# Scores by token in the head, tokens 128 to a tile in order of time, and the closing sums on VectorE

## The edit

- A tile now holds 128 tokens in order of time; `x`, the normalised rows, `g` and the output are moved in runs of 512 bytes, and transposes and output products are without a stride.
- The gate scores come straight by token: a product of the bias row over the whole half, then for each tile a product with the transposed tokens as weights. The padded gate weights, the copy of the scores and their transposes are gone.
- The tiles of the normalisation are dealt out anew: GpSimd 12 (16 before), VectorE 10 (8), ScalarE 10 (8); GpSimd's come before the decay series, and ScalarE's order of copies is another. The split of the second bias moves from VectorE to GpSimd.
- The load of W2 is issued after the stores of the normalised rows. TensorE runs ten projections before the inversion, not eight, and fetches its first registers before the first transpose of gathered rows; it waits for W2 later.
- All eight closing sums are on VectorE.

```diff
-INV_AFTER = 2 * NBB
+TANH_AFTER = 2 * NBB
+INV_AFTER = TANH_AFTER + 2
...
+POOL_TILES = [(0, 1)] * NBB + [(0,)] * NBB
+DVE_TILES = [(3,)] * 2 + [()] * 2 + [(1, 3)] * NBB
+ACT_TILES = [(2,)] * 2 + [(2, 3)] * 2 + [(2,)] * NBB
...
-        x_v = x.rearrange("b (c p j) d -> p (b c) j d", p=P, j=TPB)
-        out_v = out.rearrange("b (c p j) d -> p (b c) j d", p=P, j=TPB)
-        xn_v = xn_rows.rearrange("(c p j) d -> p c j d", p=P, j=TPB)
-        g_v = g_rows[0:TOK, :].rearrange("(c p j) d -> p c j d", p=P, j=TPB)
-        every = lambda a, j: a.rearrange("p (q j) -> p j q", j=TPB)[:, j, :]
+        x_v = x.rearrange("b (n p) d -> p (b n) d", p=P)
+        out_v = out.rearrange("b (n p) d -> p (b n) d", p=P)
+        xn_v = xn_rows.rearrange("(n p) d -> p n d", p=P)
+        g_v = g_rows[0:TOK, :].rearrange("(n p) d -> p n d", p=P)
...
# SyncE
             sp.dma_start(w1[:, :, :], W1.rearrange("e d h -> d e h")).then_inc(ld_w1, 16)
+            for b in range(BATCH):
...
+                sp.dma_start(xn_v[:, b * HALF:(b + 1) * HALF, :],
+                             xn_sb[:, b * HALF:(b + 1) * HALF, :]).then_inc(xn_stored, 16)
+
             sp.dma_start(w2[:, :, :], W2.rearrange("e (c p) d -> p (e c) d", p=P)).then_inc(ld_w2, 16)
...
# GpSimd
-            pool.wait_ge(ld_small, 16 * 2)
-            g.tensor_copy(wgpad[:, :, 0:E], wg[:, :].unsqueeze(1).to_broadcast([P, TPB, E])).then_inc(wg_ready, 1)
+            for k in range(NB):
+                if k % NBB == 0:
+                    pool.wait_ge(ln_ready, k // NBB + 1)
+                for j in POOL_TILES[k]:
+                    n = k * TPB + j
+                    g.tensor_scalar(xn_sb[:, n, :], x_sb[:, n, :], rstd[:, n:n + 1], nbias[:, n:n + 1],
+                                    ALU.mult, ALU.add).then_inc(xn_pool, 1)
 
             pool.wait_ge(dec_ready, 1)
...
-            for c in POOL_SUMS:
-                cols = slice(c * TPB, (c + 1) * TPB)
-                pool.wait_ge(prod_ready, c + 1)
-                g.tensor_tensor(g_sb[:, cols, :], g_sb[:, cols, :], x_sb[:, cols, :], ALU.add).then_inc(out_pool, 1)
...
# VectorE
-            finish_stats(1, go_on=normalise_first_half)
+            finish_stats(1, go_on=lambda: None)
...
-            split_bias()
             pick_experts(0)
...
-                if c and c - 1 not in POOL_SUMS:
+                if c:
...
# ScalarE
             for k in range(NBB):
                 normalise(k)
+            deviation(1)
             copy_xnT(0)
-            deviation(1)
             copy_xnT(1)
+            normalise(4)
+            normalise(5)
+            copy_xnT(2)
+            normalise(6)
+            normalise(7)
+            copy_xnT(3)
             act.wait_ge(ld_small, 16 * 2)
             mix_here(0)
-            copy_xnT(2)
             mix_here(1)
-            copy_xnT(3)
-            for k in range(NBB, NB):
-                normalise(k)
-            act.wait_ge(ld_bg, 16 * TPB)
-            copy_logits(0)
             copy_xnT(4)
+            copy_xnT(5)
             mix_here(2)
-            copy_xnT(5)
             copy_xnT(6)
+            copy_xnT(7)
             mix_here(3)
-            copy_xnT(7)
             mix_here(4)
-            copy_logits(1)
...
# TensorE
-                    last = t.transpose(every(psT[k % 2][:, :], j), xn_sb[:, k * TPB + j, :], ident[:, :])
+                    last = t.transpose(psT[k % 2][:, j * P:(j + 1) * P], xn_sb[:, k * TPB + j, :], ident[:, :])
...
-                if k == 0:
-                    pe.wait_ge(wg_ready, 1)
+                if j == 0:
+                    pe.wait_ge(ld_small, 16 * 2)
+                    pe.wait_ge(ld_bg, 16)
+                    t.matmul(psB[h][:, 0:HN * E], all_on[0:1, 0:P],
+                             bg_row[:, :].unsqueeze(1).to_broadcast([1, HN, E]), start=True, stop=False)
                 pe.wait_ge(xnT_ready, k + 1)
-                last = t.matmul(psL[h][:, :], wgpad[:, :, :].rearrange("p j c -> p (j c)")[:, j * P:(j + 1) * P],
-                                xnT[:, h, 1 + j * BLK:1 + (j + 1) * BLK], start=j == 0, stop=j == NBB - 1)
+                for i in range(TPB):
+                    n = j * TPB + i
+                    last = t.matmul(psB[h][:, n * E:(n + 1) * E], xnT[:, h, 1 + n * P:1 + (n + 1) * P],
+                                    wg[:, :], start=False, stop=n == HN - 1)
...
-            def logits_by_token(h):
...
-                    last = t.transpose(psB[h][:, i * P:(i + 1) * P], every(lgT[:, h, :], i), ident[:, :])
...
-                    last = t.matmul(S_BANK[q][:, j * P:(j + 1) * P], every(rw[q], j), wT[:, 3, :],
+                    last = t.matmul(S_BANK[q][:, j * P:(j + 1) * P], rw[q][:, j * P:(j + 1) * P], wT[:, 3, :],
                                     start=True, stop=True)
...
-            transpose_rows(0)
             pe.wait_ge(experts_ready, 1)
-            pe.wait_ge(bias_ready, 1)
-            pe.wait_ge(sel_ready, 3)
-            pe.wait_ge(ld_w2, 16)
             experts.fetch_for(0)
             pe.wait_ge(held_ready, 1)
             held.fetch_for(0)
+            transpose_rows(0)
+            pe.wait_ge(bias_ready, 1)
+            pe.wait_ge(sel_ready, 3)
...
                 if n == LAG:
                     pe.wait_ge(idx_ready, 1)
+                    pe.wait_ge(ld_w2, 16)
```

More of the change, by code:

```diff
@@ L31 @@
 LAG = 2
-POOL_SUMS = (1, 3, 5)
 DEEP = LAG + 1
@@ L45 @@
 SPARE = NS * P
-XLOADS = NB
+XLOADS = 8
 STAT = 6
@@ L61, with tiles_upto @@
 BK = 3 * BQ
+def tiles_upto(tiles, k):
+    return sum(len(tiles[m]) for m in range(k + 1))
 class Steps:
@@ L130, in mixture_kernel @@
         w2 = sb("w2", [P, E * HC, P])
+        w2_e = w2[:, :, :].rearrange("p (e c) d -> p e (c d)", c=HC)
         wnat = sb("wnat", [P, 4, P])
@@ L133, in mixture_kernel @@
         wg = sb("wg", [P, E])
-        wgpad = sb("wgpad", [P, TPB, P + 32])
-        bgp = sb("bgp", [P, 1])
-        lgT = sb("lgT", [P, BATCH, BLK])
+        bg_row = sb("bg_row", [1, E])
+        tabs = sb("tabs", [P, BATCH * BLK])
         b1_nat = sb("b1_nat", [BQ, P])
@@ L143, in mixture_kernel @@
         b1T = sb("b1T", [P, BQ])
+        b1T_e = b1T[:, :].rearrange("p (e c) -> p e c", c=HC)
         tmix = sb("tmix", [P, 1])
@@ L208, in mixture_kernel @@
         sidx = sb("sidx", [P, NS], I32)
-        lgT_f = lgT[:, :, :].rearrange("p b t -> p (b t)")
-        ecmp, match, rcmp = (lgT_f[:, m * NS * E:m * NS * E + n * E].rearrange("p (n e) -> p n e", e=E)
+        ecmp, match, rcmp = (tabs[:, m * NS * E:m * NS * E + n * E].rearrange("p (n e) -> p n e", e=E)
                              for m, n in enumerate((NS, NS, NT)))
@@ L236, in mixture_kernel @@
         psK = [psY, psH0, psH1]
-        psL = [psH0, psH1]
         psB = [psG, psS]
@@ L272, in mixture_kernel @@
         xm_ready = sem("xm_ready")
-        wg_ready = sem("wg_ready")
         ld_bg = sem("ld_bg")
-        logits_ps = sem("logits_ps")
-        lg_ready = sem("lg_ready")
         eps_ready = sem("eps_ready")
@@ L308, in mixture_kernel @@
         out_dve = sem("out_dve")
-        out_pool = sem("out_pool")
         stored = sem("stored")
@@ L331, in _ @@
             for j in range(XLOADS):
-                sp.dma_start(x_sb[:, j * TPB:(j + 1) * TPB, :], x_v[:, j, :, :]).then_inc(ld_x[j], 16)
+                tiles = slice(j * NT // XLOADS, (j + 1) * NT // XLOADS)
+                sp.dma_start(x_sb[:, tiles, :], x_v[:, tiles, :]).then_inc(ld_x[j], 16)
             for t, w in enumerate((Wk, Wv, Wr, Wo)):
@@ L335, in _ @@
             sp.wait_ge(bias_clear, 1)
-            for j in range(TPB):
-                sp.dma_start(bgp[j * 32:j * 32 + E, :], bg.rearrange("(e o) -> e o", o=1)).then_inc(ld_bg, 16)
+            sp.dma_start(bg_row[:, :], bg.rearrange("(o e) -> o e", o=1)).then_inc(ld_bg, 16)
             sp.dma_start(b1_nat[:, :], b1.rearrange("e (c h) -> (e c) h", h=P)).then_inc(ld_bias, 16)
@@ L344, in _ @@
             sp.dma_start(w1[:, :, :], W1.rearrange("e d h -> d e h")).then_inc(ld_w1, 16)
-            sp.dma_start(w2[:, :, :], W2.rearrange("e (c p) d -> p (e c) d", p=P)).then_inc(ld_w2, 16)
[L347 to L353, removed]
+            for b in range(BATCH):
+                sp.wait_ge(xn_pool, tiles_upto(POOL_TILES, (b + 1) * NBB - 1))
+                sp.wait_ge(xn_dve, tiles_upto(DVE_TILES, (b + 1) * NBB - 1))
+                sp.wait_ge(xn_act, tiles_upto(ACT_TILES, (b + 1) * NBB - 1))
+                sp.dma_start(xn_v[:, b * HALF:(b + 1) * HALF, :],
+                             xn_sb[:, b * HALF:(b + 1) * HALF, :]).then_inc(xn_stored, 16)
+            sp.dma_start(w2[:, :, :], W2.rearrange("e (c p) d -> p (e c) d", p=P)).then_inc(ld_w2, 16)
             sp.wait_ge(experts_ready, 1)
@@ L369, in _ @@
                 tiles = slice(c * TPB, (c + 1) * TPB)
-                sp.dma_start(g_sb[:, tiles, :], g_v[:, c, :, :]).then_inc(g_loaded[c], 16)
+                sp.dma_start(g_sb[:, tiles, :], g_v[:, tiles, :]).then_inc(g_loaded[c], 16)
```

(78 more changed lines are left out.)

## The program it belongs to

```python
xn = _layernorm(x, axis=-1)
# attention: xm mixes a token with the one before it
xm = xn * time_mix + xs * (1.0 - time_mix)
k = jnp.exp(jnp.minimum(xm @ Wk.T, K_CLAMP)); v = xm @ Wv.T; r = xm @ Wr.T
wkv, sum_k = einsum(Wm, k * v), einsum(Wm, k) + K_EPS   # Wm: decay by lag, per head
s = (jax.nn.sigmoid(r) * wkv / sum_k) @ Wo.T
# experts
top1 = jnp.argmax(xn @ Wg + bg, axis=-1)
h = jax.nn.relu(xn @ W1[e] + b1[e]); y = h @ W2[e] + b2[e]  # e = top1 of the token
x = x + s * jax.nn.silu(y)
```

## Where the time went without the edit

| | before |
|---|---|
| median of 3 runs | 157.26 us |
| the profiled execution | 157.07 us |
| its span in the profile | 155.0 us |
| mean granted TensorE clock | 0.976 |
| busy: TensorE / VectorE / ScalarE / GpSimd | 142.4 / 122.9 / 102.5 / 101.2 us |
| chain that ended last, by engine | PE 76%, DMA 6%, POOL 5%, DVE 5% |
| its largest lines | L1064 24% and L1047 23% (the two expert layers), L1079 10% (output product), L989 9% (projections) |
| load of one 256 KB block of x / of g, issue to landing | 5.9 us / 4.5 us |
| DMA moved | 27.96 MB in 15808 packets |

### Profiler output for the unedited kernel

The page is one execution under the profiler, slowest core; times in us unless marked ns, Lnnn a source line. Parts: engine busy times, 40 slices in busy tenths (PEclk is TensorE's granted clock), DMA queues, the critical chain, the costliest instruction groups (busy, mean ns, idle before and its releaser), DMA issues.

```text
span 155.0 us, 3350 instructions
## 1 busy us (share of the span) xinstructions
PE 142.4 (92%) x954; PEld 115.1 (74%) x954; DVE 122.9 (79%) x262; ACT 102.5 (66%) x295; POOL 101.2 (65%) x149
## 2 busy tenths in 40 slices
PE   7994989999759999999999999999999999999950
PEld 2441554544245878878889999999999999999950
DVE  0589898599999999999999999999999920004970
ACT  1954896698638877677788777777766667614700
POOL 7978880000877787877777787778778777720840
PEclk9999999999987999999999999999999999999995
DMA  5871999970443534434535555456455441119963
GB/s 83 275 262 26 324 350 294 362 277 0 169 169 118 186 123 155 133 123 132 175 108 199 173 189 189 169 169 208 171 178 196 166 145 53 51 41 301 376 262 135
DMA packets 15808, 27.96 MB, mean 180 GB/s; under 512 B 2952, under 2 KB 3520, under 8 KB 15792
## 3 DMA queue, kind: packets, MB, share of 16 engines
q1 hardware_dynamic: 12944, 23.10, 42.8%
q0 software_dynamic: 2272, 4.66, 10.5%
q10 hardware_dynamic: 576, 0.01, 0.2%
HBM read 10.78 MB, written 6.75 MB: 113 GB/s over the span
## 4 chain that ended last, share of the span: by engine, by line
PE 76%; DMA 6%; POOL 5%; DVE 5%; issue 2%; ACT 2%; ACTq 1%; DVEq 0%
PE ps L1064 24%; PE ps L1047 23%; PE ps L1079 10%; PE ps L989 9%; DMA wg<-in_L_ffn_Wg 4%; PE ps L948 3%; PE ps L1038 2%; DMA xg<-xn_rows,gidx 2%; PE ps L939 2%; POOL ser L441 2%; DVE ohlo L607 2%; PE ps L1059 1%; POOL xn_sb L452 1%; PE ps L957 1%; ACT lgT L805 1%
## 5 line engine op out<-in xcount | busy, mean ns | idle before, releaser
L460 POOL DMA_INDIRECT xg<-xn_rows,gidx x32 | 34.5, 1079 | 25.2 <-DVE gidx L658 15.8
L467 POOL DMA_INDIRECT g_rows<-gout,sidx x39 | 42.3, 1086 | 11.9 <-issue 9.8
L1047 PE MATMUL ps<-xn_sb,w1e 128*128 x312 | 42.0, 278 | 0.0
L857 ACT ACTIVATE ohhi_hidif<-ps,b1T 128x128 f32<-128x128 f32 x104 | 29.8, 367 | 15.2 <-PE ps L1047 15.1
L1047 PEld LDWEIGHTS ps<-xn_sb,w1e 128*128 128x128 f32 x312 | 38.6, 195 | 0.2 <-issue 0.2
L1064 PE MATMUL ps<-w,ohhi_hidif 128*128 x208 | 28.7, 281 | 0.0
L1064 PEld LDWEIGHTS ps<-w,ohhi_hidif 128*128 128x128 f32 x208 | 25.3, 192 | 2.5 <-issue 2.3
L989 PE MATMUL ps<-xmT,wT 128*128 128x512 f32 x48 | 24.3, 620 | 0.0
L748 DVE TENSOR_TENSOR kT<-ps,kT 128x512 f32<-128x512 f32 x8 | 5.4, 688 | 18.4 <-ACT kT L917 17.3
L857 ACT ACTIVATE hidT<-ps,b1T 128x128 f32<-128x128 f32 x52 | 14.9, 372 | 7.0 <-PE ps L1047 7.0
L1079 PE MATMUL ps<-wT,xnT 128*128 128x128 f32 x64 | 15.1, 397 | 0.0
(11 more groups left out here) (165 smaller groups left out, 219.7 us busy)
## 6 DMA issues: line engine op xcount, KB each, us to landing
w1e<-w SPq DMA_DIRECT2D x39, 256.0 KB
x_sb<-in_L_attn_x SPq DMA_DIRECT2D x8, 256.0 KB, 5.9
w<-in_L_ffn_W SPq DMA_DIRECT2D x1, 2048.0 KB, 9.6
xn_rows<-xn_sb SPq DMA_DIRECT2D x2, 1024.0 KB, 11.9
kT<-g_rows SPq DMA_DIRECT2D x8, 256.0 KB, 4.5
out_x<-kT SPq DMA_DIRECT2D x8, 256.0 KB, 2.4
g_rows<-gout,sidx POOLq DMA_INDIRECT x39, 2.3
xg<-xn_rows,gidx POOLq DMA_INDIRECT x32, 3.0
```

The lines of the kernel that those rows point to most:

```text
L460: g.indirect_dma_start(xg[j][:, :], None, xn_rows, bass.IndirectOffsetOnAxis(gidx[:, s:s + 1], 0)).then_inc(gathered[j], 16)
L467: g.indirect_dma_start(g_rows, bass.IndirectOffsetOnAxis(sidx[:, s:s + 1], 0), gout[j][:, :], None).then_inc(scattered[j], 16)
L857: last = s.activation(hidT[n % DEEP][:, cols], psH[n % DEEP][:, cols], ACT.Relu, bias=b1T[:, bass.ds(experts.of(n) * HC + c, 1)])
L1047: last = t.matmul(psH[n % DEEP][:, cols], w1e[n % W1_RING][:, cols], xgT[:, bass.ds(held.of(n), 1), :].rearrange("p o t -> p (o t)"), star ...
```

## Expected

TensorE was taken to bound the middle, unchanged, so the ends decide: -2.0 us to the index table, -1.2 at the second transpose, +1.1 in the tail, sum -2.1 us, giving 155.2 us, range 153.2 to 157.6.

## Measured

Run time went up by 6.6%.

The changed kernel takes **168.39 us** (median of 10 runs, 166.98 to 171.24) against 157.29 us before (156.87 to 158.16): ratio 1.0657, 95% interval 1.0617 to 1.0697. It is 11 us slower. The profiled execution took 168.41 us, with a span of 166.5 us (155.0 before).

The account below looks back on a forecast made before the run.

Parts of the forecast that it names:

- the sum: Whole kernel: -2.0 (head), -1.2 (second transpose) and +1.1 (tail) give -2.1 us, so 155.2 us.
- the slow start after idle time: First expert layer: TensorE's slow-clock start after its 2.77 us idle before the second transpose of gathered rows stays.
- The rival named as strongest: Loads of x and gathered result: 512-byte rows slow each some 2 us, head gains kept, 159 us; slower overall given 0.09.
- the gain of the head: Head, up to the index table: earlier first tiles and scores without copy or transposes, carried as 2.0 us.
- I carry 2.0 us to the index table: Head: tiles about 1.3 us earlier, scores save about 1.5 us; not all counts, so index table 2.0 us earlier.
- both obstacles: Head: three projections stand before the ranks and two more products before the inversion; part of why only 2.0 us is carried.
- The second transpose waits only for its gather; I take 1.2 us: First gathered rows: register fetches move ahead of both transposes, winning 1.2 us of TensorE's 2.77 us idle.
- The tail, +1.1 us: Closing sums: VectorE, with all sixteen operations, ends near 152.4 us instead of 151.32, 1.1 us later.
- the sixteen operations: Tail: VectorE's closing products and sums, all sixteen on it at about 0.67 us each, set its later end.
- the middle, which the prediction left unchanged: First expert layer at 44.83 us to the last at about 134.3: TensorE hardly idles, the change adds and removes nothing.

## Afterwards

### Why the prediction was wrong

**The main cause was not in the sum at all.** The forecast was 155.2 us; measured were 168.39. It took TensorE's work in the head at the speed of the kernel before and asked only what each engine waited for. The new score products load 128 columns of weights and stream 8 columns; with 64 of them among the transposes, the granted clock fell from 2.4 to 1.2 GHz at about 19 us and stayed there until 39.5 us. All of TensorE's work in that stretch ran at half speed: four transposes took 1.09 us instead of 0.60, and the index table came 10 us later. With the same products streamed over 128 columns, the rest of the change in place, the clock stayed full in that stretch and the kernel took 158.25 us against 168.39. With only the scores of the old kernel replaced by the new ones it took 167.35 us against 157.2. So the 8-column products are necessary for the loss and nearly enough for it. Pauses before the scores are not the cause: with 128 columns and pauses at least as long (1.17, 0.19 and 1.10 us against 0.72, 0.18 and 1.10) the clock stayed full.

A slower clock in the head was not considered; the prediction knew only the slow start after idle time. The trace of the kernel before did show that the clock moves: after the 2.77 us pause the first expert layer took 1.72 us, in a stretch (44 to 49 us) with a mean clock of 0.66, against 0.89 us in the middle. But that fall followed idle time, and nothing in that trace shows one in a busy stretch.

**The rival named as strongest was not the cause, though part of it is there.** It was that runs of 512 bytes slow the loads of `x` and `g` by 2 us each, for 159 us. Issuing the eight loads of `x` took 3.99 us before and 5.65 to 7.08 us in the changed kernel and three variants of it, all with short runs, the loads of `g` 3.66 us and 5.50 to 6.10. At `x` less than that arrived: the last step of the first half's statistics started at 12.01 us before and at 11.38 to 12.89 in those four. At `g` most did: from the first issue to the end of the last SiLU it was 9.17 us before and 10.50 to 11.06 in those four. The 158.25 us with the clock repaired lie near the rival's 159 partly by luck, since the gain of the head that it counted in did not come.

**"I carry 2.0 us to the index table": nothing arrived, even without the clock's fall.** With 128 columns and ten projections the table came at 37.83 us in one trace and at 39.33 in another (38.02 before); the two differ by when the statistics were ready, 11.38 and 12.89 us. Counted from there it took 26.45 and 26.44 us, and 26.01 before: 0.4 us more, not 2.0 less. The scores did come early: the second half's first reduction started 15.30 us behind the statistics instead of 16.74. But in the first of these traces the running counts, ready at 29.13 us, waited behind three projections until 30.36, and the one-hot tables, ready at 36.35, waited behind the two added projections, so that the table came 1.48 us behind them. The prediction named both obstacles and gave them too little. With the two projections moved back that gap was 0.55 us and the table came 25.51 us behind the statistics; the kernel took 157.29 us against 157.65.

**"The second transpose waits only for its gather; I take 1.2 us": at most 0.7 us.** The wait was as forecast: with the register fetches moved ahead, the gather's landing released the second transpose. From the index table to the first expert layer it was 6.81 us before; with the clock repaired 6.22 and 6.12 with ten projections and 7.51 with eight, and 7.27 in the changed kernel. How much is left depends on when the two gathers land.

**The tail, +1.1 us: right to VectorE's last sum, too much to the end.** The output products fell to half (7.31 from 15.09 us) and brought nothing, as forecast. From the first issue of a load of `g` to VectorE's last sum it was 12.93 us before and 14.05 after, 1.12 more; but from the start of the output products to the end of the span only 0.42 more (21.12 against 20.70). With the scores over 128 columns it was 14.90 to the last sum and 22.23 to the end. That the sixteen operations are what costs was not borne out: with three sums back on GpSimd VectorE finished sooner (12.88 us) but the time did not fall. Issuing the loads of `g` took 3.66 us before and 5.80 after, and the SiLUs came one by one behind them; how much of the tail the short runs cost was not measured by itself.

**The sum.** Forecast -2.1 us; without the clock's fall +1.05 (158.25 against 157.2). In the trace of that kernel, whose span is 1.3 us longer, the first expert layer starts 0.78 us earlier (0.63 of it from earlier statistics), the end from the output products on is 1.53 us longer, and the middle, which the prediction left unchanged, is 0.55 us longer (90.02 against 89.47); why the middle grew stays open. With the clock's fall it is +11.1.

### What to carry to other kernels

Before replacing a wide product by many narrow ones, ask what TensorE's clock will do: a row full of nines in the busy view is no proof of a full clock, so read the clock row beside it. If a narrow product sits behind a full weight load anyway, try padding it with zeros to the width of the load; here that cost 0.10 us for eight products and kept the clock. And when a step is brought forward, list what stands in line on the engine that must take it up next; here two queues of projections ate all of a 1.4 us gain.

### What the hardware showed

- In two kernels products of 8 columns behind loads of 128, eight to a group between four transposes, ended in half clock with TensorE busy 5.00 of every 5.00 us. The Trainium skill, "TensorE: Matmul & The Clock Gate", section "What's actually happening", says that the clock is set by how busy the engine has been recently. The trace agrees only if busy means something other than the profile's busy share: by that share this stretch was the busiest of the head, and the kernel before, busy 4.44 and 4.66 of 5 us, kept 2.4 GHz.
- With 128 columns in place of 8, and pauses of 1.17, 0.19 and 1.10 us before the first of them, the clock stayed at 2.4 GHz.
- The full clock came back at about 39.5 us, during the projections (512 columns each) that had begun at 36.22.
- At full clock eight products with 128 columns took 1.16 us and eight with 8 columns 1.06, and their weight loads 0.97 us in both: here the weight loads set the pace, and the columns ran beside them.
- The issue of 256 KB in runs of 512 bytes took about 0.7 to 0.9 us on the engine that issues it (5.65 to 7.08 us for eight), about 0.5 us in runs of 2 KB (3.99 and 4.45 for eight).
